# A decoder block on one core, with and without the identity products in its TensorE order

### Which function is being tuned?

```python
x = x + attn(layernorm(x))            # gated delta rule, 16 heads of 16, then an MLP of width 1024 inside
x = x + xattn(layernorm(x), context)  # softmax cross-attention, 16 heads of 16
x = x + moe(layernorm(x))             # 8 experts, each takes its 512 best of 4096 tokens
# gated delta rule, per head and time step:
Sst = Sst * g_t
kS  = einsum('bhk,bhkv->bhv', k_t, Sst)
Sst = Sst + b_t * einsum('bhk,bhv->bhkv', k_t, v_t - kS)
o_t = einsum('bhk,bhkv->bhv', q_t, Sst)
```

### Which lines change?

Fourteen entries are taken out of SCHEDULE: eleven of thread A (three of phase 0, one of phase 1, three of phase 2, one of phase 3, three of phase 5) and three of thread X (before s 3, s 9 and s 15). All other entries stay in their order. The waits of the removed stages go with them. The functions remain, uncalled.

```diff
--- before.py
+++ after.py
@@ -339,24 +339,21 @@
         ("A", "norm", 1), ("A", "norm", 2), ("A", "h0", 0), ("A", "h0", 1), ("B", "u", 0), ("X", "kproj", 0),
         ("A", "h0", 2), ("A", "h0", 3), ("X", "norm", 2), ("R", "proj", 0), ("X", "split", ("k", 0)),
         ("B", "s", 0), ("B", "state", 0), ("X", "split", ("k", 1)), ("X", "vproj", 0), ("B", "u", 1),
-        ("A", "warm", (0, 1)), ("A", "warm", (0, 2)), ("A", "warm", (0, 3)), ("X", "h3T", 0), ("A", "h1T", 0),
-        ("B", "s", 1), ("R", "norm", 0), ("R", "norm", 1), ("X", "qproj", 0), ("B", "state", 1), ("B", "u", 2),
-        ("A", "warm", (1, 0)), ("A", "streams", 0), ("X", "split", ("q", 0)), ("B", "s", 2), ("B", "state", 2),
-        ("A", "streams", 1), ("R", "norm", 2), ("A", "qkv", 0), ("B", "u", 3), ("X", "split", ("q", 1)),
-        ("B", "s", 3), ("A", "qkv", 1), ("B", "state", 3), ("B", "u", 4), ("A", "keys", 0), ("B", "s", 4),
-        ("B", "own", 0), ("R", "h5T", 0), ("A", "gates", 0), ("B", "state", 4), ("A", "khat", 0),
-        ("A", "gates", 1), ("A", "gates", 2), ("A", "gates", 3), ("A", "gates", 4), ("A", "gates", 5),
-        ("B", "u", 5), ("A", "khat", 1), ("A", "khat", 2), ("A", "gates", 6), ("A", "decay", 0),
-        ("A", "warm", (2, 1)), ("A", "warm", (2, 3)), ("B", "s", 5), ("B", "state", 5), ("A", "warm", (2, 4)),
-        ("A", "kqT", 0), ("X", "bias", 0), ("R", "route", 0), ("B", "u", 6), ("A", "decay", 1),
-        ("R", "share", 0), ("A", "kqT", 1), ("B", "s", 6), ("B", "state", 6), ("A", "warm", (3, 0)),
-        ("A", "scores", 0), ("X", "s", 0), ("X", "s", 1), ("X", "s", 2), ("X", "warm", 3), ("X", "s", 3),
+        ("X", "h3T", 0), ("A", "h1T", 0), ("B", "s", 1), ("R", "norm", 0), ("R", "norm", 1), ("X", "qproj", 0),
+        ("B", "state", 1), ("B", "u", 2), ("A", "streams", 0), ("X", "split", ("q", 0)), ("B", "s", 2),
+        ("B", "state", 2), ("A", "streams", 1), ("R", "norm", 2), ("A", "qkv", 0), ("B", "u", 3),
+        ("X", "split", ("q", 1)), ("B", "s", 3), ("A", "qkv", 1), ("B", "state", 3), ("B", "u", 4),
+        ("A", "keys", 0), ("B", "s", 4), ("B", "own", 0), ("R", "h5T", 0), ("A", "gates", 0), ("B", "state", 4),
+        ("A", "khat", 0), ("A", "gates", 1), ("A", "gates", 2), ("A", "gates", 3), ("A", "gates", 4),
+        ("A", "gates", 5), ("B", "u", 5), ("A", "khat", 1), ("A", "khat", 2), ("A", "gates", 6),
+        ("A", "decay", 0), ("B", "s", 5), ("B", "state", 5), ("A", "kqT", 0), ("X", "bias", 0),
+        ("R", "route", 0), ("B", "u", 6), ("A", "decay", 1), ("R", "share", 0), ("A", "kqT", 1), ("B", "s", 6),
+        ("B", "state", 6), ("A", "scores", 0), ("X", "s", 0), ("X", "s", 1), ("X", "s", 2), ("X", "s", 3),
         ("X", "s", 4), ("A", "scores", 1), ("X", "s", 5), ("X", "s", 6), ("X", "s", 7), ("B", "u", 7),
         ("X", "nsplit", (0, 0)), ("X", "nsplit", (0, 1)), ("A", "scores", 2), ("X", "s", 8),
-        ("X", "nsplit", (0, 2)), ("A", "scores", 3), ("X", "nsplit", (0, 3)), ("X", "warm", 9), ("X", "s", 9),
-        ("B", "out", 0), ("A", "gC", 0), ("A", "solve", 0), ("X", "n", 0), ("X", "s", 10), ("A", "solve", 1),
-        ("A", "warm", (5, 0)), ("A", "warm", (5, 1)), ("B", "oT", 0), ("A", "warm", (5, 2)), ("X", "s", 11),
-        ("X", "s", 12), ("X", "s", 13), ("A", "solve", 2), ("X", "s", 14), ("X", "warm", 15), ("A", "solve", 3),
+        ("X", "nsplit", (0, 2)), ("A", "scores", 3), ("X", "nsplit", (0, 3)), ("X", "s", 9), ("B", "out", 0),
+        ("A", "gC", 0), ("A", "solve", 0), ("X", "n", 0), ("X", "s", 10), ("A", "solve", 1), ("B", "oT", 0),
+        ("X", "s", 11), ("X", "s", 12), ("X", "s", 13), ("A", "solve", 2), ("X", "s", 14), ("A", "solve", 3),
         ("X", "s", 15), ("A", "solve", 4), ("X", "t", 0), ("X", "nsplit", (1, 0)), ("A", "solve", 5),
         ("X", "nsplit", (1, 1)), ("A", "solve", 6), ("A", "solve", 7), ("A", "solve", 8), ("X", "t", 1),
         ("X", "nsplit", (1, 2)), ("A", "solve", 9), ("X", "nsplit", (1, 3)), ("A", "solve", 10),
```

### What does the profiler show before the change?

The page is one execution under the profiler, slowest core; times in us unless marked ns, Lnnn a source line. Parts: engine busy times, 40 slices in busy tenths (PEclk is TensorE's granted clock), DMA queues, the critical chain, the costliest instruction groups (busy, mean ns, idle before and its releaser), DMA issues. The chain is left out here.

```text
span 2000.5 us, 49590 instructions
## 1 busy us (share of the span) xinstructions
PE 1637.9 (82%) x20628; PEld 1126.9 (56%) x20628; DVE 1297.0 (65%) x3381; ACT 794.3 (40%) x1730; POOL 208.9 (10%) x221
## 2 busy tenths in 40 slices
PE   3378898988988988888888989888989875139996
PEld 2256565666666656666666666666666552125553
DVE  3665968696968776867777877777777513663211
ACT  2134544444444444444444544454545342012220
POOL 2010101010100000000000000000000000034532
PEclk7579999999999999999999998999999788559998
DMA  4001120303030303030303030303030311611321
GB/s 136 1 7 38 32 60 22 65 17 65 16 70 11 79 2 78 3 79 2 79 2 79 2 79 2 79 2 79 2 74 6 69 45 30 194 33 28 51 40 21
DMA packets 73765, 88.84 MB, mean 44 GB/s; under 512 B 12448, under 2 KB 66928, under 8 KB 69360
## 3 DMA queue, kind: packets, MB, share of 16 engines
q1 hardware_dynamic: 67296, 76.62, 16.8%
q0 software_dynamic: 6144, 8.52, 2.6%
q10 hardware_dynamic: 144, 0.88, 0.1%
HBM read 60.70 MB, written 25.30 MB: 43 GB/s over the span
## 5 line engine op out<-in xcount | busy, mean ns | idle before, releaser
L917 DVE TENSOR_TENSOR tmp<-A,T 128x30 f32<-128x30 f32 (+14 forms) x480 | 166.4, 347 | 14.0
L915 DVE TENSOR_TENSOR T<-T,tmp 128x30 f32<-128x30 f32 (+14 forms) x480 | 158.4, 330 | 14.0
L1010 DVE TENSOR_REDUCE nmax<-psX 128x2 f32<-128x512 f32 x176 | 114.2, 679 | 31.9 <-PE psX L1340 31.6
L927 DVE TENSOR_TENSOR U<-U,psB 32x256 f32<-32x256 f32 x128 | 53.4, 417 | 113.3 <-PE psB L1233 112.2
L1284 PE MATMUL psB<-oT,w 128*128 128x256 f32 x512 | 117.6, 384 | 0.7 <-ACT oT L648 0.7
L1291 PE MATMUL psB<-w,gel 128*128 128x256 f32 x512 | 115.7, 379 | 1.6 <-ACT gel L657 1.6
L1178 PE MATMUL psA<-ident 128*128 128x512 bf16 x330 | 110.8, 456 | 7.3 <-ACT KQT L589 7.0
L499 POOL TENSOR_TENSOR bg<-gt,gam 128x32 f32<-128x32 f32 x16 | 4.0, 253 | 1071.1 <-DVE gam L880 1071.1
L1663 DVE TENSOR_TENSOR y<-ps,bdn 128x256 f32<-128x256 f32 x32 | 13.5, 421 | 156.7 <-PE ps L1732 156.7
L1284 PEld LDWEIGHTS psB<-oT,w 128*128 128x128 f32 x512 | 96.2, 193 | 13.5 <-ACT oT L648 1.1
L1291 PEld LDWEIGHTS psB<-w,gel 128*128 128x128 f32 x512 | 94.9, 190 | 14.0 <-ACT gel L657 2.0
(11 more groups left out here) (297 smaller groups left out, 3881.1 us busy)
## 6 DMA issues: line engine op xcount, KB each, us to landing
q_stack<-q_scratch SPq DMA_DIRECT2D x128, 128.0 KB, 4.7
k_stack<-k_scratch SPq DMA_DIRECT2D x32, 384.0 KB, 5.1
k_scratch<-k_parts SPq DMA_DIRECT2D x96, 64.0 KB
q_scratch<-q_parts SPq DMA_DIRECT2D x96, 64.0 KB
wdn<-in_L_ffn_W_down SPq DMA_DIRECT2D x8, 640.0 KB
token_table<-hx SPq DMA_DIRECT2D x16, 264.0 KB, 2.2
xt<-in_x SPq DMA_DIRECT2D x16, 256.0 KB, 2.7
k_stack<-k_scratch SPq DMA_DIRECT2D x16, 256.0 KB, 6.2
```

The source lines that it names most:

```text
L915: ca.note(TT(T[:, s + 1:C, 0:m], T[:, s + 1:C, 0:m], t3, ALU.subtract))
L917: ca.note(TT(t3, A[:, s + 1:C, s:s + 1].broadcast_to([P, n, m]), T[:, s:s + 1, 0:m].broadcast_to([P, n, m]), ALU.mult))
L1010: nc.vector.tensor_reduce(nmax[:, half, :, k], ring_bank("s", h).rearrange("p (t s) -> p t s", s=S), AX.X, ALU.min).then_inc(max_ready, 1)
```

### How long did it take before?

| | |
|---|---|
| time, median of 3 runs | 2008.89 us (2003.9 to 2018.2) |
| profiled execution | 2002.32 us, span 2000.5 us |
| TensorE matmul busy | 1637.9 us, 82% |
| VectorE busy | 1297.0 us, 65% |
| ScalarE busy | 794.3 us, 40% |
| GpSimd busy | 208.9 us, 10% |
| granted TensorE clock, mean | 0.898 of full speed |
| one steady turn, from a scores product at 1000.38 us to the same one of the next turn at 1099.40 us | 99.0 us |

### What happened to the run time?

New time over old: 1.0144, so slower.

The changed kernel took 2038.22 us (median of 4 runs, 2034.56 to 2040.25) against 2007.14 us for the kernel before (4 runs, 2003.9 to 2018.2). The ratio is 1.0144, with a 95% interval of 1.0115 to 1.0174: the kernel became slower by 1.4%, about 31 us. The profiled execution took 2036.79 us with a span of 2035.0 us.

What follows compares the result with a forecast made beforehand. TensorE was taken to set the pace of the loop, with VectorE the limit at the scores stages. About 60 us saved against 77 us lost added 17 us to the 2009 us median: 2026 us, range 1962 to 2085 us.

Steps and rivals of the forecast that it cites:

- 28 products fill about 8.3 us: In a steady turn, the 28 removed products were estimated at 8.3 us of TensorE time, at 0.25 or 0.48 us each.
- 4.2 us of these are exposed: Per steady turn, the part of the 8.3 us on the path, above all the six products after 1007.86, saved.
- about three more half-clock stretches of 3.4 us: Per steady turn, without the full-array products in small-product and wait places, TensorE's clock falls about three more times, or longer.
- The price: Each added half-clock stretch costs up to half its length, 1.7 us, where TensorE leads; three cost 5.1 us a turn.
- a steady turn's balance by 15: Saving of 4.2 us and loss of 5.1 us per steady turn, each taken over 15 turns of the sixteen-batch loop.
- about 60 us saved: Over 15 turns, the gain from exposed products left out, 4.2 us in each turn.
- 77 us lost: Over 15 turns, the cost of three more half-clock stretches a turn, 5.1 us in each.
- six more products than forecast: Forecast as hidden: six at 1060.34 (1.5 us), one pair covering a VectorE wait, and about 2.5 us under the scores.
- The rival of the forecast: Real products hold the clock alone, or half-clock stretches hide under VectorE: about 1965 us; faster by over 1% given 0.30.

### Why the forecast held: the products were cheap where they stood, and the real ones slowed down without them

**The main cause.** Leaving out the 14 stages set TensorE time free, but the clock fell more often and for longer, and the real products became slower by nearly as much. The identity products had 141.6 us of busy time in the sums by line. Real products ran at the same time in 29.4 us of that, so the engine had 112.2 us of them alone, and without them the busy time of the old trace is 1525.7 us. The changed kernel was busy for 1629.1 us: about 103 us came back as slower products. The time at half clock rose from 408 to 631 us. TensorE's idle time, the span less its busy time, rose from 362.6 to 405.9 us, by 43.3 us: waits that the products had covered came to light. The sum closes: 103.4 less 112.2 is the 8.8 us by which busy time fell, and 43.3 less 8.8 is the 34.5 us between the spans. That the missing products are what let the clock fall is read from the traces, and no run isolated it.

**Where the time went.** The transposes of OT come once in a turn, and the first of them serves as its mark. Between two marks lie thirteen steady turns in each kernel, with all four threads at work. Their means, in us:

| stretch of a turn | before | after | of it at half clock, before | after |
|---|---|---|---|---|
| mark to the transposes of h3 | 14.30 | 14.00 | 2.2 | 1.2 |
| to the first product by wqkv | 5.79 | 7.19 | 0.0 | 2.9 |
| to the transposes of hx | 12.69 | 12.70 | 0.1 | 0.2 |
| to the first transpose of keys and queries | 4.72 | 3.96 | 2.3 | 1.4 |
| to the first product of the delta rule's scores | 5.62 | 7.27 | 0.0 | 4.7 |
| to the output transposes of thread B | 16.30 | 15.69 | 3.9 | 8.9 |
| to the next mark | 38.92 | 39.28 | 2.6 | 4.8 |
| whole turn | 98.3 | 100.1 | 11.0 | 24.1 |

Two stretches lost 3.05 us a turn together, and both had run wholly at full clock before. The first of them is the clearest. The transposes of h3 wait for ScalarE. In the turns shown here they start 13.44 us behind the mark in both kernels, so the six identity products ahead of them had cost nothing. But in ten of the thirteen turns after, and in none before, the clock fell right behind them, and the eight products of the query projection ran slowly. Before, in the turn that begins at 1048.79, and after, in the one that begins at 980.53:

```profile
1063.89 1.99 PE L1118 MATMUL psX<-h3T,xwq 128*128 128x256 f32 x8
```

```profile
993.97 0.66 PE L1100 MATMUL psX<-con,h 128*128 128x128 f32 x4 [1.82 <-ACT h L697]
...
995.63 3.67 PE L1115 MATMUL psX<-h3T,xwq 128*128 128x256 f32 x8
```

**The bound engine and the saving.** The forecast was that TensorE leads most of a steady turn, that 28 products fill about 8.3 us of it, and that 4.2 us of these are exposed. Alone on the engine they filled 7.3 us. That many would be hidden held, and more were than forecast. The six ahead of the transposes of h3 are one case: without them the wait for ScalarE grew from 0.42 to 1.82 us, over thirteen steady turns from 5.5 to 23.7 us, 1.4 us a turn. The next two, and four behind the transposes of hx, had covered waits for U, and those grew from 13.2 to 29.9 us in the thirteen turns, or 1.3 us a turn. In all, the idle time of a steady turn grew by 2.8 us (137.7 to 173.9 us over thirteen turns). Fourteen of the 28 stand ahead of the first transpose of keys and queries, and where the clock was full in both kernels they saved nothing: the stretch from h3 to wqkv took 5.79 us with and without its two, the one from hx to the key transposes 3.7 to 3.8 us with and without its six. The exposed ones are among the other fourteen, eight of them between the scores and the output transposes. There four turns before, with 6.2 to 7.2 us at half clock, took 17.5 us in the mean, and nine after, with 5.9 to 7.8 us, took 15.6 us. Whole turns point the same way: the one from 1146.86 to 1247.07 us before had about 16 us at half clock and took 100.2 us; five turns after, with 17.1 us, took 98.4 to 99.2 us. That suggests a real saving of 1 to 2 us a turn at an equal clock, less than half of the 4.2 us, from few turns that scatter.

**The clock.** The forecast was about three more half-clock stretches of 3.4 us in a turn, 10 us more at half clock. Measured over thirteen steady turns, the time at half clock rose from 11.0 to 24.1 us a turn, by 13.1 us. The kind of place was right: around the transposes of h3, of keys and queries, the scores and the output transposes. The price was put at half the length, 1.7 us each, where TensorE leads. That held there: in the changed kernel the stretch from h3 to wqkv took 5.79 us in the three turns without a fall of the clock and 7.43 to 7.48 us in the nine with one of 3.4 us. It did not hold under the scores, where VectorE leads in part: it was busy 5.80, 3.88 and 5.64 of 6 us in three pieces of this stretch, at 0.68 to 0.75 of the full clock.

```profile
1028.53:1034.53 6.00, 5.92 (x210) 4.07 (x209) 5.80 (x13) 0.00 (x0) 0.00 (x0) 0.72 0.19 61
1034.53:1040.53 6.00, 4.44 (x147) 3.81 (x143) 3.88 (x7) 1.12 (x3) 0.00 (x0) 0.68 0.03 5
1040.53:1046.53 6.00, 5.29 (x27) 3.24 (x26) 5.64 (x15) 3.56 (x6) 0.00 (x0) 0.75 0.00 0
```

Here the time at half clock grew by 5.0 us a turn, more than in any other stretch, and the stretch still became 0.6 us shorter without its eight identity products. A single price for all places can't be read off: within the thirteen turns before, a turn gets 0.43 us longer for each us at half clock, within the thirteen after only 0.19 us. This is a correlation, not a cause that was tested.

The Trainium skill, page "TensorE: Matmul & The Clock Gate", section "Terms", puts the penalty of time below the full clock at that time multiplied by one minus the clock ratio. By that rule the 223 us more at half clock are an estimated 111 us of slower work. The trace agrees for the engine, with about 103 us of busy time back, but the span grew by only 34.5 us: what is charged to the engine is not what the kernel pays.

**What the forecast left out: turns that stay at half clock, and the filling of the pipeline.** Short stretches are not all that came. In two steady turns after, the clock fell ahead of the transposes of keys and queries and stayed down for 34.1 and 37.5 us without a break; no steady turn before has one over 10.2 us. The windows of these two turns and of a usual one after:

```profile
373.44:477.79 104.35, 94.89 (x1210) 68.64 (x1205) 74.43 (x191) 47.07 (x104) 6.78 (x9) 0.78 0.18 39
877.83:980.53 102.70, 93.00 (x1214) 66.78 (x1205) 74.56 (x191) 46.91 (x104) 6.78 (x9) 0.80 0.18 39
980.53:1079.06 98.53, 84.15 (x1211) 60.82 (x1205) 74.28 (x191) 46.79 (x104) 6.79 (x9) 0.91 0.19 41
```

They took 4.2 to 5.8 us longer than the usual turn, with the same VectorE work (74.3 to 74.6 us) and about 9 to 11 us more of TensorE busy time. Here is a part of the first of them, the scores up to the output transposes, all products at half clock:

```profile
422.66 1.17 PE L1158 MATMUL psA<-KQT 32*32 32x64 f32 x64
...
439.01 1.06 PE L1100 MATMUL psB<-con,U 128*128 128x128 f32 x4
```

And the same two places of the usual turn, where the clock came back in between:

```profile
1024.66 0.84 PE L1158 MATMUL psA<-KQT 32*32 32x64 f32 x64 [0.56 <-ACT KQT L586]
...
1040.61 1.06 PE L1100 MATMUL psB<-con,U 128*128 128x128 f32 x4
```

From the scores to the output transposes the two turns took 16.35 and 15.95 us, nearly the same, though 16.4 us of the one and 7.3 of the other were at half clock. The slow turn lost its time ahead of that: its scores begin 49.2 us after the mark, those of the usual turn 44.1 us. Of these 5.1 us, 2.6 were lost before the transposes of hx, to shorter falls of the clock, and 2.5 behind them, within the long one. So half clock is dear where key transposes, routing products and state products follow each other on TensorE, and nearly free under the scores.

The forecast also multiplied a steady turn's balance by 15, and so took the filling turns for steady ones. They cost 12.5 us of the 34.5. In the third turn the delta rule's preparation, its recurrence and the cross-attention run without the last thread. From its first scores product to its projection by wo, before and after:

```profile
210.68:228.25 17.57, 15.35 (x458) 10.48 (x458) 17.16 (x32) 3.85 (x7) 2.58 (x3) 1.00 0.02 4
```

```profile
218.51:239.44 20.93, 19.71 (x445) 13.37 (x445) 17.70 (x36) 4.08 (x7) 2.30 (x3) 0.56 0.01 3
```

The clock was 1.00 before and 0.56 after, and the same stretch of the schedule took 17.6 and 20.9 us. Before, VectorE was busy nearly all of that time (17.16 us); after, TensorE was (19.71 us), so at the low clock the lead passed to it.

**The sum.** The forecast balanced about 60 us saved against 77 us lost, and so 17 us over the old time. Its own terms give less: 15 times 4.2 us is 63, and the net 13.5 us. Measured were 31 us in the medians. The direction was right, though the forecast gave a slowdown of over 1% a chance of only 0.47, and the mechanism was the one named: hidden products bring nothing, and the clock falls without them. The sizes were off. The saving at an equal clock looks like a fraction of the 4.2 us a turn, since six more products than forecast, those behind the transposes of hx, were covered by waits. The price of 1.7 us held where TensorE leads and was too high under the scores. And the loss in filling the pipeline, over a third of the whole, was missing. The steady turns alone lost 22.7 us, 1.7 us each against the 0.9 us that the terms give. That the total came out near is in part luck: two terms, both too large, partly cancelled. The rival of the forecast, that real products hold the clock alone or that the slow stretches hide, applies in part only: eight of the thirteen steady turns after took 98.4 to 99.5 us and are not longer than several before (up to 101.0 us), but they are no shorter than the mean of 98.3 us.

**What stays open.** Whether streaming or the share of the array at work keeps the clock; whether the waits of the removed stages did anything; and which of the 14 stages matter. The place of the first loss points to the three ahead of the transposes of h3, but no run left out these alone.

### What carries over to other kernels?

An engine's busy time that is taken out is not time won: ask for each place what the engine will do instead. If it waits for another engine, the time turns into that wait; if its clock then falls, slower real work fills it up. Products that are hidden in a wait cost nothing, and taking them out can still cost: look at what runs right behind them, and at which clock. Count the time at half clock by place, as the same fall costs half its length where TensorE leads and next to nothing where another engine does. Cost the filling of a pipeline apart from its steady turns; here it was 12.5 of 34.5 us.

### What did the runs show of the hardware?

The clock does not only drop for a moment. In the changed kernel it stayed at half for 34.1 and 37.5 us in two of thirteen turns of the same program. TensorE was anything but idle in the first of these stretches: it was busy 31.85 of 34.10 us.

```profile
408.70:442.80 34.10, 31.85 (x490) 23.04 (x490) 26.88 (x56) 9.46 (x18) 4.11 (x5) 0.50 0.28 55
```

In five other turns the clock was down for 17.1 us in all. The same instructions in the same order thus gave turns from 98.4 to 104.4 us. Where TensorE waited 1.82 us for ScalarE ahead of the h3 transposes, the clock dropped right behind them in ten of thirteen turns; where six full-array products left 0.42 us of that wait, it did in none of thirteen. The cost of a lower clock also hangs on its place: 3.4 us at half clock cost 1.7 us in the query projection, and in the one pair of turns compared 9 us more of it cost 0.4 us under the scores (16.35 against 15.95 us).
